# A two-layer decoder on one core: work of cross attention, weight cutting, block attention and expert tiles moved between engines and put in another order

**Profiler page.** One profiled execution on the slowest core, in us unless ns is written; L12 is line 12 of the kernel. 1 busy time (PEld: TensorE's weight loads), 2 busy tenths in 40 slices (PEclk: granted clock), 3 DMA queues, 4 the chain that ended last, 5 costly groups with the idle time before them and its releaser, 6 DMA issues. The chain is left out here.

```text
span 2694.3 us, 60801 instructions
## 1 busy us (share of the span) xinstructions
PE 1991.6 (74%) x21300; PEld 1616.6 (60%) x21301; DVE 1712.0 (64%) x3064; ACT 1201.4 (45%) x2008; POOL 1305.5 (48%) x1172
## 2 busy tenths in 40 slices
PE   6877748787730399999999999567668788601785
PEld 4555535665520299999999999456546566401674
DVE  5999947888859744433444433466648888677554
ACT  4666625555523144444444444344335555320353
POOL 5777734545438245554555554321145544350574
PEclk8899959989855599999999999779879988755898
DMA  2111010000037123332223332300010000070220
GB/s 69 38 40 39 32 51 9 12 12 12 5 110 253 31 41 50 49 51 48 47 48 49 50 51 48 67 26 0 0 40 13 12 12 8 21 232 0 66 69 24
DMA packets 98853, 123.54 MB, mean 46 GB/s; under 512 B 10877, under 2 KB 87296, under 8 KB 98753
## 3 DMA queue, kind: packets, MB, share of 16 engines
q0 software_dynamic: 31680, 48.25, 9.9%
q1 hardware_dynamic: 58272, 64.75, 7.7%
q10 hardware_dynamic: 8800, 9.18, 1.0%
HBM read 77.56 MB, written 42.21 MB: 44 GB/s over the span
## 5 line engine op out<-in xcount | busy, mean ns | idle before, releaser
L1714 POOL DMA_INDIRECT x_kept<-L_y,L_token x142 | 251.2, 1769 | 354.1 <-DVE L_gate L1829 168.1
L1823 DVE TENSOR_TENSOR L_hT_lo<-L_h,L_hT_hi 128x512 f16<-128x512 f32 x330 | 228.6, 693 | 226.5 <-ACT L_hT_hi L1789 226.5
L244 PE MATMUL L_YB<-L_down_hi,L_hT_hi 128*128 x1320 | 360.8, 273 | 15.5 <-DVE L_r L1848 14.1
L244 PE MATMUL L_HB<-L_xT_hi,L_up_hi 128*128 128x256 f16 x1320 | 361.8, 274 | 11.0 <-DVE L_xT_lo L1817 11.0
L245 PE MATMUL L_HB<-L_xT_lo,L_up_hi 128*128 128x256 f16 x1320 | 361.6, 274 | 0.0
L246 PE MATMUL L_HB<-L_xT_hi,L_up_lo 128*128 128x256 f16 x1320 | 361.6, 274 | 0.0
L245 PE MATMUL L_YB<-L_down_lo,L_hT_hi 128*128 x1320 | 360.6, 273 | 0.0
L246 PE MATMUL L_YB<-L_down_hi,L_hT_lo 128*128 x1320 | 360.5, 273 | 0.0
L1684 POOL DMA_INDIRECT L_rows<-gated_rows,L_token x188 | 188.4, 1002 | 187.1 <-SPq L1622 130.5
L1779 ACT ACTIVATE L_xT_hi<-L_XB 128x512 f16<-128x512 f32 x94 | 56.4, 600 | 469.9 <-PE L_XB L1733 323.4
L1788 ACT ACTIVATE L_h<-L_HB 128x512 f32<-128x512 f32 x330 | 196.5, 596 | 99.9 <-PE L_HB L246 90.5
(11 more groups left out here) (451 smaller groups left out, 6245.4 us busy)
## 6 DMA issues: line engine op xcount, KB each, us to landing
gated_rows<-L_x ACTq DMA_DIRECT2D x2, 4224.0 KB, 17.2
x_kept<-L_x SPq DMA_DIRECT2D x2, 4096.0 KB, 14.6
r_raw<-in_L_ffn_up_w SPq DMA_DIRECT2D x16, 512.0 KB, 4.1
r_raw<-in_L_ffn_down_w SPq DMA_DIRECT2D x16, 512.0 KB, 4.0
r_raw<-in_L_ffn_W SPq DMA_DIRECT2D x16, 512.0 KB, 4.1
ga_xt<-in_xT SPq DMA_DIRECT2D x16, 256.0 KB, 2.9
ga_xb<-in_x SPq DMA_DIRECT2D x16, 256.0 KB, 2.8
L_x<-ga_xn SPq DMA_DIRECT2D x16, 256.0 KB, 2.5
```

What stands on the lines that cost most here:

```text
L244: pe.matmul(out, s_hi, m_hi, start=start, stop=False)
L1714: pool.indirect_dma_start(x_rows, token(s, t), y[s % RING][:, t, :], None, compute_op=ALU.add).then_inc(added, 16)
L1823: dve.tensor_tensor(hT[u % 2].lo[:, 2 * g:2 * g + 2, :], h32[g % 2][:], high, ALU.subtract)\
```

**Timings so far.**

| what | value |
|---|---|
| time, median of 3 | 2693.53 us (2693.46 to 2693.73) |
| the profiled execution's own time, its span | 2696.06 us, 2694.3 us |
| busy: TensorE, VectorE, ScalarE, GpSimd | 1991.6, 1712.0, 1201.4, 1305.5 us |
| first cross attention, first to last first-score matmul | 399.5 to 750.6 us |
| first router, logits ready to token table written | 783.8 to 924.6 us |
| experts of the first layer, first to last scaled tile | 952.4 to 1712.3 us |
| block attention, first score to last turn of rows | 1778.5 to 1951.8 us |
| second cross attention, first to last first-score matmul | 1979.0 to 2329.3 us |
| experts of the second layer, up to the end | about 2500 to 2694 us |

**Reference program.**

```python
# x, ctx: (32, 128, 256); every layer is x = layernorm(x + f(x))
def xattn(x, ctx):                      # both layers, 16 heads of 16
    q, k, v = x @ Wq + bq, ctx @ Wk + bk, ctx @ Wv + bv
    return softmax(q @ k.T / 4) @ v @ Wo + bo
def L0_ffn(x):                          # 8 experts of 256 -> 1024 -> 256, best 4 of each row
    w, i = top_k(softmax(x @ router_w), 4)
    return sum(w / w.sum() * (gelu(x @ up_w[i]) @ down_w[i]))
def L1_attn(x):                         # blocks of 128 rows, one head, keys serve as values
    q, k = x @ w_q, x @ w_k
    return softmax(masked(q @ k.T / 16)) @ k @ w_out + b_out
def L1_ffn(x):                          # 8 experts of 256 -> 512 -> 256, one for each row
    return prob[e] * (gelu(x @ W1[e]) @ W2[e])
x = norm(x + L0_attn(x)); x = norm(x + xattn(x, ctx)); x = norm(x + L0_ffn(x))
x = norm(x + L1_attn(x)); x = norm(x + xattn(x, ctx)); x = norm(x + L1_ffn(x))
```

**Modification.** Four places are touched.

Cross attention: the masking of the query's high part goes from VectorE to ScalarE, the normalization from VectorE to ScalarE (with the shift on GpSimd), and the copy of the new rows from ScalarE to a DMA. Residual, turn of the rows and cutting come one pair later than before, and the order of work on every engine is new.

Router of the first layer: the low part of the weights is made on TensorE as `ident·raw − ident·hi` and copied out by ScalarE; GpSimd cuts nothing there. Eight pieces come ahead of the count of rows, twelve between the groups of the table. Only five experts are cut in the router; the 12 pieces of the other three are cut by ScalarE and VectorE during the first three expert tiles.

Experts of the second layer: ScalarE cuts the next tile's hidden values before it normalizes the last tile; VectorE cuts before it makes the shift.

Block attention: the normalization goes to ScalarE, the copy to a DMA, the rows are turned two pairs behind, and the keys of the next pair are projected ahead of the values product.

```diff
+def over_pairs_late(eng, step):
+    for p in range(4):
+        step(p, p // 2, p % 2, p, 2)
+    with eng.Fori(0, (NP - 6) // 2) as i:
+        step(2 * i + 4, i + 2, 0, 3, 2)
+        step(2 * i + 5, i + 2, 1, 3, 2)
+    step(NP - 2, NP // 2 - 1, 0, 3, 1)
+    step(NP - 1, NP // 2 - 1, 1, 3, 0)
 # ---- cross_attention, ScalarE
+            def split_q(p, u, heads):
+                after(act, q_high, 2 * p + 2)
+                for h in heads:
+                    act.activation(q_heads[u].hi[:, h, :, :], q_cut.hi[:], ACT.Copy,
+                                   scale=mem.half_mask[:, h:h + 1]).then_inc(heads_high, 1)
             def step(p, k, u, before, more):
+                if before:
+                    exp(p - 1, 3)
+                v_hi(p, u)
+                if before >= 3:
+                    tail_xT_high(act, mem, tl, p - 3, MT[:])
                 if more:
                     q_hi(p + 1)
                 exp(p, 0)
                 if before >= 2:
-                    tail_copy_x(act, mem, tl, p - 2)
-                    tail_xT_high(act, mem, tl, p - 2, MT[:])
+                    tail_apply_act(act, tl, p - 2)
+                if more:
+                    k_hi(p + 1, 1 - u)
                 exp(p, 1)
                 if more:
-                    k_hi(p + 1, 1 - u)
+                    split_q(p + 1, 1 - u, (0, 1))
                 if before:
                     ctxT_hi(p - 1)
                 exp(p, 2)
-                exp(p, 3)
-                if more:
-                    v_hi(p + 1, 1 - u)
+                if more:
+                    split_q(p + 1, 1 - u, (2, 3))
 # ---- cross_attention, VectorE
-                mask_heads(dve, mem.half_mask, q_heads[u].hi, q_cut.hi, heads_high)
             def residual(p, u):
                 after(dve, xb_ready, p + 1)
+                after(dve, tl.xn_done, 2 * p)
                 tail_residual(dve, tl, p, MT[:], xb[u][:])
-                tail_stats(dve, tl, p, tl.r)
             def step(p, k, u, before, more):
-                maximum(p, 0)
+                maximum(p, 0, 0)
                 if before >= 2:
-                    tail_apply(dve, tl, p - 2, tl.r, tl.x_stored)
+                    residual(p - 2, u)
+                maximum(p, 0, 1)
+                if before >= 2:
+                    tail_stats(dve, tl, p - 2, tl.r)
+                if before >= 3:
+                    tail_xT_low(dve, mem, tl, p - 3, MT[:])
+                maximum(p, 1, 0)
                 if more:
                     split_q(p + 1, 1 - u)
-                maximum(p, 1)
+                maximum(p, 1, 1)
+                prob_lo(dve, p, 0, low_even)
...
 # ---- cross_attention, TensorE
+            def turn_x(p):
+                after(pe, tl.r_done, p + 2 if not isinstance(p, int) else min(p + 2, NP))
+                after(pe, tl.xT_low, p)
+                tail_transpose(pe, mem, tl, p, MT)
             def step(p, k, u, before, more):
-                both_scores(p, 0, u)
+                all_scores(p, 0, u)
+                if before:
+                    values(p - 1, 2, 1 - u)
+                if before >= 3:
+                    turn_x(p - 3)
                 if more:
                     proj_q(p + 1)
                 subtract_maximum(p, 0)
+                all_scores(p, 1, u)
                 if before:
                     values(p - 1, 3, 1 - u)
-                if before >= 2:
-                    tail_transpose(pe, mem, tl, p - 2, MT)
-                first_scores(p, 1, u, 0)
-                scores(p, 1, u)
                 if more:
                     proj_k(p + 1, 1 - u)
-                first_scores(p, 1, u, 1)
                 subtract_maximum(p, 1)
-                both_scores(p, 2, u)
+                all_scores(p, 2, u)
                 values(p, 0, u)
...
 # ---- router of the first layer
+        def rest_of(pe, n):
+            cut, source, e, blocks, size = jobs[n]
+            pe.wait_ge(cut_high, n + 1)
+            after(pe, rest_read, n - 1)
+            for h in range(2):
+                bank = REST[(2 * n + h) % 4]
+                pe.matmul(bank, mem.ident, half(n, blocks_of_raw(n), h), start=True, stop=False)
+                last = pe.matmul(bank, minus[:], half(n, cut.hi[:, e, blocks, :], h), start=False, stop=True)
+            last.then_inc(rest_done, 1)
+        def rest_to_low(act, n):
+            cut, source, e, blocks, size = jobs[n]
+            act.wait_ge(rest_done, n + 1)
+            for h in range(2):
+                last = act.activation(half(n, cut.lo[:, e, blocks, :], h), REST[(2 * n + h) % 4], ACT.Copy)
+            last.then_inc(rest_read, 1)
+    def tensor(pe, piece):
+        pieces = 4 * (E - LATE)                 # LATE = 3
+        first = 8
+        for n in range(first):
+            piece(n)
         pe.wait_ge(chosen_done, 1)
         count_rows(pe, mem, chosen, BEFORE, TILES).then_inc(counted, 1)
-        table.tensor(pe)
+        groups = table.count // GROUP
+        share = [first + (pieces - first) * g // groups for g in range(groups + 1)]
+        table.tensor(pe, lambda g: [piece(n) for n in range(share[g], share[g + 1])])
 # ---- sorted_experts: late pieces in the first three steps of the first layer
+                    for n in late_at(s):        # ScalarE; VectorE subtracts likewise
+                        cut, source, e, blocks, size = late[n]
+                        act.wait_ge(raw_loaded[n % LR], 16 * (n // LR + 1))
+                        act.activation(cut.hi[:, e, blocks, :], late_raw(n), ACT.Copy).then_inc(late_high, 1)
 # ---- sorted_experts: TensorE, step 3
+                if isinstance(s, int) and s == 3 and late:
+                    pe.wait_ge(late_low, len(late))
 # ---- sorted_experts: ScalarE (VectorE: shifts moved behind h_lo likewise)
+                if more >= 1:
+                    h_hi(s + 1, (u + 1) % RING)
                 if out_rows is not None and not first:
                     apply(s - 1, (u - 1) % RING)
-                if more >= 1:
-                    h_hi(s + 1, (u + 1) % RING)
 # ---- window_attention: ScalarE
                 high(p, probT, PB[:, :, 0:P], pT_done, pT_high)
+                if before >= 2:
+                    tail_xT_high(act, mem, tl, p - 2, XB[:])
...
+                if more:
+                    high(p + 1, keys[1 - u], KEYS[:], keys_done, keys_high)
                 high(p, oT, OB[:], o_done, o_high)
                 if before:
-                    tail_copy_x(act, mem, tl, p - 1)
-                    tail_xT_high(act, mem, tl, p - 1, XB[:])
-                if more:
-                    high(p + 1, keys[1 - u], KEYS[:], keys_done, keys_high)
+                    tail_apply_act(act, tl, p - 1)
 # ---- window_attention: TensorE
                 transpose_softmax(p)
+                if before >= 2:
+                    turn_x(p - 2)
                 if before:
                     output(p - 1)
                 if more >= 2:
                     proj_q(p + 2)
                     proj_k(p + 2)
+                if more:
+                    proj_keys(p + 1, 1 - u)
                 values(p, u)
-                if before:
-                    after(pe, tl.xT_low, p - 1)
-                    tail_transpose(pe, mem, tl, p - 1, XB)
-                if more:
-                    proj_keys(p + 1, 1 - u)
```

More of the change, by code:

```diff
@@ L853, in _ @@
             load(1, 0, 1)
-            over_pairs_deep(sp, step)
+            over_pairs_late(sp, step)
+            tail_send_x(sp, mem, tl, NP - 2)
+            tail_send_x(sp, mem, tl, NP - 1)
+            sp.wait_ge(tl.x_stored, 16 * NP)
         def prob_lo(eng, p, n, done):
@@ L922, in q_hi @@
                 after(act, q_done, p + 1)
[L923 removed]
+                after(act, heads_high, HG * p)
+                after(act, q_low, 2 * p)
                 for m in range(DB):
@@ L972, in _ @@
             q_hi(0)
+            split_q(0, 0, range(HG))
             w.high(act, WV)
             k_hi(0, 0)
-            v_hi(0, 0)
             w.high(act, WO)
             ct_hi(1, 0, 1)
-            over_pairs_deep(act, step)
-            tail_copy_x(act, mem, tl, NP - 2)
+            over_pairs_late(act, step)
+            exp(NP - 1, 3)
+            tail_xT_high(act, mem, tl, NP - 3, MT[:])
+            tail_apply_act(act, tl, NP - 2)
+            ctxT_hi(NP - 1)
             tail_xT_high(act, mem, tl, NP - 2, MT[:])
-            ctxT_hi(NP - 1)
-            tail_copy_x(act, mem, tl, NP - 1)
+            tail_apply_act(act, tl, NP - 1)
             tail_xT_high(act, mem, tl, NP - 1, MT[:])
@@ L986, in _, with maximum @@
         def _(dve):
[L987 to L991, removed]
+            def maximum(p, n, a):
+                after(dve, a_done, 2 * (4 * p + n) + a + 1)
+                dve.tensor_reduce(neg_max[n % 2][:, 4 * a:4 * a + 4], A[:], AX.X, ALU.max, negate=True)\
+                    .then_inc(max_done, 1)
             def split_q(p, u):
@@ L1059, in _ @@
             add_bv(0)
```

(95 more changed lines are left out.)

79 lines of the change are left out of this document (40 added, 39 removed).

**After the run.** New time over old: 0.9156, so faster.

The changed kernel takes 2465.38 us (2464.74 to 2467.1) against 2693.49 us: a ratio of 0.9156, interval 0.9141 to 0.9172. The profiled execution has a span of 2463.0 us, 231.3 us less than before.

What follows compares the result with a forecast made beforehand. It took TensorE's busy time to become the cross attentions' limit once VectorE was relieved. Stages' savings add: 80 + 30 + 25 + 14 = 149 us, so about 2545; it said 2550 us, range 2500 to 2612.

Steps and rivals of the forecast that it cites:

- Cross attention: VectorE's load as the limit, 80 us: Both cross attentions: two jobs off VectorE, which TensorE waits for, save 40 of roughly 360 us a stage, 80 us together.
- the 40 of the forecast: Each cross attention: 40 us saved of a stage's roughly 360 us by taking two jobs off VectorE.
- a fifth of VectorE's work: Cross attention: without normalization (41.0 us) and masking (34.4 us), VectorE has about a fifth less to do.
- The rival that a longer chain over GpSimd, ScalarE and a DMA would pace the stage: Cross attention: handovers cost 1 us in each of 32 pairs, TensorE's pieces eat the router's gain; about 2725 us, slower 0.03.
- Cross attention: TensorE's busy time as a floor: Both cross attentions: with VectorE relieved, TensorE's busy time, 82% of each stage, becomes the limit.
- First router: 45 less, 15 later, net 30 us: First router: 45 us less without GpSimd's work, perhaps 15 later as TensorE finishes eight weight pieces before counting; net 30 us.
- Late pieces: zero: First expert tiles: the twelve weight pieces cut there should hide behind ScalarE and VectorE, costing zero.
- Block attention: 25 us: Block attention: TensorE's 45.6 us wait before turning normalized rows goes, part returns as other waits; 25 us saved.
- Last experts: 14 us, GpSimd close behind: Last expert layer: cutting first saves 14 us of TensorE's idle time, with GpSimd, busy 35 us of 50, close behind.
- The 26 us of idle time: Last expert layer: TensorE idles 7.8 us in 50, taken as about 26 us over the stage.

**Why the time fell by 228 us and not by 143.**

The main cause is the new order of work in the two cross attentions, together with the move of the normalization to ScalarE, which gained nothing in the old order when both jobs were moved there. These two stages are 138 of the 231 us between the profiled executions. The first of them took 351.1 us before, 318.5 with the new order alone, 354.5 with the moves of work alone, and 281.5 with both.

A row maximum goes from TensorE to VectorE and back. In the new order TensorE always has a values product, a projection or a turn of rows between the scores and the subtraction of their maxima; with the subtraction put directly behind the scores, and the same work on the same engines, the stage went from 281.5 to 352.6 us, and TensorE waited 57.4 us ahead of the subtractions instead of 0.2. In the kernel before one subtraction in four stood directly behind its scores, and that was one of several places where TensorE waited: of its 68.8 us of waits in the stage, 33 stood ahead of the first scores, 13.4 ahead of the subtraction, 13.6 ahead of products that need a low part from GpSimd, and 8.8 ahead of the turn of the normalized rows. With the new order alone 1.8 us are left ahead of the subtraction and nothing at the last two places, but 40.9 us ahead of the first scores; with the normalization off VectorE as well, these are 21.6 us.

**Cross attention: VectorE's load as the limit, 80 us.** This step failed. The prediction saw TensorE wait for VectorE, saw VectorE busy for 81%, and concluded that less work on VectorE shortens the wait and TensorE's busy time becomes the limit. With the two jobs moved to ScalarE in the old order, VectorE's busy time fell from 80% to 61% of the stage, TensorE waited the same 36.6 us ahead of the first scores, and the kernel took 2702.78 us, 0.4% more than before. In that order the wait was the time of handovers and not of a queue at VectorE. A busy share of 81% looks like a saturated engine; the sign against it was that VectorE itself waited 45.7 us for TensorE's first scores in the same stage, and 88.8 us once the two jobs were gone. The Trainium skill says in Perfetto Trace Analysis, Optimizing Scalar/DVE Operations, that giving work of a saturated VectorE to ScalarE may make sense. Here VectorE was busy but not saturated, and in the old order the move gained nothing: 354.5 us instead of 351.1.

Less work on VectorE did count once the order was new, but the two moves are not alike. With both jobs back on VectorE the stage took 318.5 us, with the mask alone 277.0 us, against 281.5 us in the changed kernel. Moving the normalization, measured with the mask on VectorE, is worth about 41 us a stage, 19 of waits and 22 of TensorE's busy time at a higher clock; moving the mask costs 4.5 us, and the kernel with the mask left on VectorE took 2452.81 us. Why VectorE's load matters in one order and not in the other is not shown, and in the old order neither job was moved alone.

That TensorE's idle time fell by 68.8 - 26.9 = 42 us in a stage, close to the 40 of the forecast, is luck: the cause named for it gave nothing by itself. The two jobs are also not a fifth of VectorE's work but 75.4 of its 279.5 us, over a quarter. The rival that a longer chain over GpSimd, ScalarE and a DMA would pace the stage did not come: TensorE no longer waits ahead of the turn of the normalized rows.

**Cross attention: TensorE's busy time as a floor.** This was the missing term. TensorE's busy time fell by 27.8 us in the first stage and by 24.5 in the second (278.9 to 254.4), because the granted clock, a mean of its levels of 2.4 and 1.2 GHz, rose from 0.90 and 0.91 to 0.99 of the upper one. Two useless matmuls ahead of every group of scores in the kernel before raised the clock to 0.96 and made the kernel 0.66% faster. The two stages' 52 us are most of the 85 us by which the prediction fell short.

**First router: 45 less, 15 later, net 30 us.** Right in mechanism, with the sizes a little off: VectorE's busy time fell by 53 us (132.3 to 78.9), the count of rows came 12.7 us late, net 40.8. With GpSimd cutting the same 20 pieces the router took 113.6 us, so 21.7 us come from the 12 pieces that were put off, and 19.1, net of the late count, from moving the other 20 to TensorE. VectorE's eight comparisons take 11.34 us at worst beside GpSimd and 2.18 without it. The Trainium skill says in SBUF — State Buffer, SBUF: two separate sides, that GpSimd and VectorE share a pair of ports, and that a GpSimd instruction and certain VectorE instructions hold it for their whole length, whichever starts first; the traces agree in kind, with 2.2 to 11.3 us for the same comparisons.

**Late pieces: zero.** This step failed too, by a smaller sum. They cost 16 us: 11.4 while the first tiles wait for the cutting on ScalarE and VectorE, and 4.8 ahead of the first tile. TensorE's longest wait there, 6.0 us, ends right behind the last four pieces on VectorE, which take 4.6 us. That the rest is the late pieces' is read from the trace; no run did without them. Taken off the 40.8, the router's part of the change is worth about 25 us.

**Block attention: 25 us.** Right in mechanism, too small: 35.8. TensorE's wait ahead of turning the rows fell from 45.6 to 20.0 us, and the clock between the first and last scores rose from 0.97 to 1.00.

**Last experts: 14 us, GpSimd close behind.** It was 27.9. GpSimd was not close behind: it had waited 40.4 us for VectorE's moments and still has 9.9 us of that wait. The 26 us of idle time, taken from a stretch in the middle, are 51.2 over the whole stage; they fell to 31.1 us, and TensorE's busy time by 7.8. No run took this part of the change, or that of the block attention, by itself.

**What to carry to other kernels.**

Before moving work off an engine that another one waits for, look whether it waits itself in the same stretch. If both wait for each other, the busy share does not tell what less work is worth: try the move alone, and try other work of the waiting engine between the two halves of the handover. The look alone does not decide it. In the old order the move gained nothing; in the new one, with both jobs on VectorE, the two engines waited for each other as well (45.3 and 36.7 us), and there moving the normalization took 41 us off the stage. Count the clock as a term: where TensorE's waits go away its busy time shrinks as well, so a stage can end up below the busy time that it had. When a change moves two jobs, try each alone; here the other one, the mask, cost 4.5 us a stage.

**What had not been expected of the hardware.**

More work made the kernel faster: 256 useless matmuls in all took the kernel's ratio to 0.9934, as the granted clock in those stages rose from 0.90 and 0.91 to 0.96 and 0.97. And one and the same VectorE instruction has very different durations in different surroundings: the normalization of 128x256 took 1322 ns in the old order of the cross attention, 711 ns in the new one with the same jobs on VectorE and almost the same on GpSimd, and 432 ns in the block attention, where GpSimd is busy for 27.74 of 149.10 us. No run parts what beside it makes the difference.
